# Vision tower on one core: first layer's turns between the embedding's last ticks, weights in parts, squares folded three times

## The diff under test

- The weights `WA` are made in four parts of six chunks, and TensorE waits for one part only before each of its first four groups. Their column means are no longer subtracted; GpSimd adds the columns up beside the stream, and VectorE puts the sums into the small map `cen_rest` that centres the product.
- VectorE folds the squares of a group with three additions in place of two, and TensorE multiplies one chunk of them by ones in place of two.
- The chain after a piece's last group has 17 steps in 11 ticks in place of 17.
- The first six turns of layer 0 run behind ticks 17, 18, 19, 21, 23 and 24, the others after the last tick; layer 0 leaves the loop. The load of its weights is issued behind the image's last, and its two maps are made at tick 16 in place of 5.

```diff
-CHAIN = 17
+CHAIN = ((0,), (1,), (2, 3), (4, 5), (6,), (7, 8), (9, 10), (), (12,), (13, 14), (15, 16))
+TOWER_TURN_BEHIND = {17: 0, 18: 1, 19: 2, 21: 3, 23: 4, 24: 5}
...
+def chain(tick):
+    for p in range(PIECES):
+        n = tick - GROUPS_P * (p + 1)
+        if 0 <= n < len(CHAIN):
+            for step in CHAIN[n]:
+                yield p, step
+
+def opening(tower_steps, skew):
+    turns = [[(t - skew * p, p) for p in range(PIECES) if 0 <= t - skew * p < tower_steps]
+             for t in range(tower_steps + skew * (PIECES - 1))]
+    for tick in range(GROUPS + len(CHAIN)):
+        yield tick, ()
+        if tick in TOWER_TURN_BEHIND:
+            yield None, turns[TOWER_TURN_BEHIND[tick]]
+    for turn in turns[len(TOWER_TURN_BEHIND):]:
+        yield None, turn
...
@@ SyncE
-                if g == 2:
-                    sp.dma_start(LW[:, :], d["layers"][0]).then_inc(w_layer, 16)
+            sp.dma_start(LW[:, :], d["layers"][0]).then_inc(w_layer, 16)
...
@@ TensorE
             def embed_group(g):
                 p, k = divmod(g, GROUPS_P)
+                if p == 0:
+                    pe.wait_ge(wa_step, 2 * k + 2)
...
             def embed_squares(g):
                 p, k = divmod(g, GROUPS_P)
-                if g == 2 * GROUPS_P:
-                    pe.wait_ge(ab_ready, 8)
-                pe.wait_ge(sq_sum, 2 * g + 2)
-                for c in (0, 2):
-                    for half in range(HALVES):
-                        last = nc.tensor.matmul(bank(p, 1)[rows(half), 0:NP], ones[:, 0:64], sqi[g % SQ_RING][:, half, c, :],
-                                                start=k == 0 and c == 0, stop=k == GROUPS_P - 1 and c == 2)
+                pe.wait_ge(sq_sum, 3 * g + 3)
+                for half in range(HALVES):
+                    last = nc.tensor.matmul(bank(p, 1)[rows(half), 0:NP], ones[:, 0:64], sqi[g % SQ_RING][:, half, 0, :],
+                                            start=k == 0, stop=k == GROUPS_P - 1)
                 last.then_inc(sq_psum, 1)
...
-            pe.wait_ge(wa_step, 3)
-            nc.tensor.matmul(B[7][:, 0:64], ones[:, :], SQ[:, 0, 0:64], start=True, stop=True).then_inc(colsum, 1)
-            pe.wait_ge(wa_step, 6)
-            for tick in range(GROUPS + CHAIN):
+            def embed_tick(tick):
                 if tick < GROUPS:
                     embed_group(tick)
+                if tick == GROUPS:
+                    pe.wait_ge(normed[0], 2)
+                    layer_maps(0, bank(0, 0), bank(0, 1))
...
+                if tick == 4:
+                    pe.wait_ge(wa_step, 2 * GROUPS_P + 2)
+                    nc.tensor.matmul(B[7][:, 0:64], ones[:, :], folded[:, 0, :], start=True, stop=True).then_inc(colsum, 1)
...
+            for tick, steps in opening(LAYER_STEPS, LAYER_SKEW):
+                if tick is not None:
+                    embed_tick(tick)
+                for step, p in steps:
+                    if p == 0 and step == 0:
+                        pe.wait_ge(ab_ready, 4)
+                    elif p == 0 and step == 3 + S0:
+                        pe.wait_ge(ab_ready, 8)
+                    layer_step(0, step, p, False)
+            layer_end(0, False)
+            with pe.Fori(1, LAYERS - 1) as i:
                 layer(i, False)
...
@@ VectorE
-            nc.vector.tensor_tensor(WA, raw_w, raw_w[:, :, DIM - 1:DIM].to_broadcast([128, CHUNKS, DIM]),
-                                    ALU.subtract).then_inc(wa_step, 1)
...
-            nc.vector.tensor_reduce(SQ[:, 0, 0:64], WA.rearrange("p c f -> p f c"), AX.X, ALU.add).then_inc(wa_step, 1)
-            dve.wait_ge(colsum, 1)
-            nc.vector.tensor_scalar(ZN[:, 1, 0:64], B[7][:, 0:64], 1.0 / FEATURES, None, ALU.mult).then_inc(wa_step, 1)
-            dve.wait_ge(wa_step, 4)
-            nc.vector.tensor_tensor(WA, WA, ZN[:, 1, 0:64].unsqueeze(1).to_broadcast([128, CHUNKS, 64]),
-                                    ALU.subtract).then_inc(wa_step, 1)
...
+            nc.vector.memset(WA[:, :, DIM - 1:DIM], 1.0)
+            for k in range(GROUPS_P):
+                at = slice(PER * k, PER * k + PER)
+                spread_over = lambda v: v.to_broadcast([128, PER, DIM - 1])
+                nc.vector.tensor_tensor(WA[:, at, 0:DIM - 1], raw_w[:, at, 0:DIM - 1], spread_over(raw_w[:, at, DIM - 1:DIM]),
+                                        ALU.subtract).then_inc(wa_step, 1)
+                dve.wait_ge(wa_step, 2 * k + 1)
+                nc.vector.tensor_tensor(WA[:, at, 0:DIM - 1], WA[:, at, 0:DIM - 1], spread_over(lnp[:, 0, at].unsqueeze(2)),
+                                        ALU.mult).then_inc(wa_step, 1)
...
                     nc.vector.tensor_tensor(sq[:, :, 0:3, :], sq[:, :, 0:3, :], sq[:, :, 3:6, :], ALU.add).then_inc(sq_sum, 1)
-                    dve.wait_ge(sq_sum, 2 * tick + 1)
+                    dve.wait_ge(sq_sum, 3 * tick + 1)
                     nc.vector.tensor_tensor(sq[:, :, 0, :], sq[:, :, 0, :], sq[:, :, 1, :], ALU.add).then_inc(sq_sum, 1)
+                    dve.wait_ge(sq_sum, 3 * tick + 2)
+                    nc.vector.tensor_tensor(sq[:, :, 0, :], sq[:, :, 0, :], sq[:, :, 2, :], ALU.add).then_inc(sq_sum, 1)
+                if tick == 3:
+                    centre_column_sums()
+                if tick == 5:
+                    sums_into_map()
...
```

More of the change, by code:

```diff
@@ L692, in build @@
         t_b1, t_wg, t_bg = topw[:, 512:520], topw[:, 520:536], topw[:, 536:552]
+        folded = NR[:, 2:4, :, :].rearrange("p q k n -> p (q k n)")[:, 0:CHUNKS // 2 * DIM] \
+            .rearrange("p (c f) -> p c f", c=CHUNKS // 2)
         raw_w = PH[:, :, :].rearrange("p m n -> p (m n)")[:, 0:CHUNKS * DIM].rearrange("p (c f) -> p c f", c=CHUNKS)
@@ L765, in embed_squares, with layer_maps @@
                 p, k = divmod(g, GROUPS_P)
-                if g == 2 * GROUPS_P:
-                    pe.wait_ge(ab_ready, 8)
-                pe.wait_ge(sq_sum, 2 * g + 2)
-                for c in (0, 2):
-                    for half in range(HALVES):
-                        last = nc.tensor.matmul(bank(p, 1)[rows(half), 0:NP], ones[:, 0:64], sqi[g % SQ_RING][:, half, c, :],
-                                                start=k == 0 and c == 0, stop=k == GROUPS_P - 1 and c == 2)
+                pe.wait_ge(sq_sum, 3 * g + 3)
+                for half in range(HALVES):
+                    last = nc.tensor.matmul(bank(p, 1)[rows(half), 0:NP], ones[:, 0:64], sqi[g % SQ_RING][:, half, 0, :],
+                                            start=k == 0, stop=k == GROUPS_P - 1)
                 last.then_inc(sq_psum, 1)
-            def layer_maps(i, logs, at):
+            def layer_maps(i, first, second):
                 pe.wait_ge(w_layer, 16 * i + 16)
-                if logs is not None:
-                    pe.wait_ge(rstd_ready[0], logs)
-                    pe.wait_ge(rstd_ready[1], logs)
                 for h in range(HEADS):
@@ L783, in layer_maps @@
                     hp = h // 2
-                    o = B[at + 2 * (h % 2)]
+                    o = second if h % 2 else first
                     nc.tensor.matmul(o[:, 64 * hp:64 * hp + 64], LW[r, L_Q + 128 * hp:L_Q + 128 * hp + 128],
@@ L796, in norm_all, with layer_step @@
                     pe_variance(pe, p, k, N)
-            def layer(i, last_layer):
-                pe.wait_ge(ab_ready, 8 * i + 8)
-                for step, p in wave(LAYER_STEPS, LAYER_SKEW):
+            def layer_step(i, step, p, last_layer):
                     if step in (0, 1):
@@ L817, in layer, with layer_end @@
                         if p == 2 and not last_layer:
-                            layer_maps(i + 1, 4 * i + 5, 1)
+                            pe.wait_ge(rstd_ready[0], 4 * i + 5)
+                            pe.wait_ge(rstd_ready[1], 4 * i + 5)
+                            layer_maps(i + 1, bank(0, 1), bank(1, 1))
                     else:
                         pe_variance(pe, p, 2 + 2 * i, N)
+            def layer(i, last_layer):
+                pe.wait_ge(ab_ready, 8 * i + 8)
+                for step, p in wave(LAYER_STEPS, LAYER_SKEW):
+                    layer_step(i, step, p, last_layer)
+                layer_end(i, last_layer)
+            def layer_end(i, last_layer):
                 pe.wait_ge(fvec_ready, i + 1)
@@ L856, in _ @@
                     last.then_inc(shift_psum, 1)
[L857 to L860, removed]
+                if tick == 4:
+                    pe.wait_ge(wa_step, 2 * GROUPS_P + 2)
+                    nc.tensor.matmul(B[7][:, 0:64], ones[:, :], folded[:, 0, :], start=True, stop=True).then_inc(colsum, 1)
+                for p, step in chain(tick):
                     if step == 1:
@@ L865, in _ @@
                     elif step == 6:
+                        if p == 0:
+                            pe.wait_ge(wa_step, 2 * GROUPS_P + 4)
                         pe.wait_ge(z_scaled, p + 1)
@@ L874, in _ @@
                         pe_variance(pe, p, 1, N)
```

(127 more changed lines are left out.)

## What the kernel has to compute

```python
def _L0_tok_ref(img, ...):
    x = img.reshape(Bsz, 3, GRID, P, GRID, P)
    x = x.transpose(0, 2, 4, 1, 3, 5).reshape(Bsz, NPATCH, PD)
    x = _ln(x, ln_p1_g, ln_p1_b) @ W_patch + b_patch
    x = _ln(x, ln_p2_g, ln_p2_b)
    x = jnp.concatenate([jnp.broadcast_to(cls, (Bsz, 1, DIM)), x], axis=1) + pos
    for i in range(DEPTH):
        h = _ln(x, attn_ln_g[i], attn_ln_b[i])
        q, k, v = jnp.split(h @ Wqkv[i], 3, axis=-1)
        a = jax.nn.softmax(jnp.einsum('bhqd,bhkd->bhqk', to_heads(q), to_heads(k)) * scale, axis=-1)
        o = jnp.einsum('bhqk,bhkd->bhqd', a, to_heads(v))
        x = x + o @ Wo[i] + bo[i]
        h = _ln(x, ff_ln_g[i], ff_ln_b[i])
        x = x + gelu(h @ W1[i] + b1[i]) @ W2[i] + b2[i]
    ...
```

## Where the time went without the edit

| | us |
|---|---|
| median of 3 runs | 677.34 (672.47 to 678.88) |
| the profiled execution, its own time | 675.57 |
| its span in the trace | 673.4 |
| mean granted TensorE clock in it | 0.939 |

### One profiled run, no edit

The page is one execution under the profiler, slowest core; times in us unless marked ns, Lnnn a source line. Parts: engine busy times, 40 slices in busy tenths (PEclk is TensorE's granted clock), DMA queues, the critical chain, the costliest instruction groups (busy, mean ns, idle before and its releaser), DMA issues.

```text
span 673.4 us, 21373 instructions
## 1 busy us (share of the span) xinstructions
PE 599.6 (89%) x9270; PEld 429.6 (64%) x9270; DVE 331.4 (49%) x711; ACT 397.4 (59%) x892; POOL 174.4 (26%) x238
## 2 busy tenths in 40 slices
PE   4999869988988988997689999996988989899996
PEld 3666547746756765773577777665766767675553
DVE  6567525326415523532266645669655376554200
ACT  3679646576567658657746957752444433443764
POOL 6000331202212112112622110147643355420000
PEclk9999969999999998999968999997888887877999
DMA  8999160000000000000000001000000000000000
GB/s 334 428 428 411 58 238 31 2 1 29 0 0 29 0 0 1 2 2 1 1 2 3 2 4 33 3 1 2 3 3 3 3 3 3 3 2 2 1 18 17
DMA packets 7184, 35.56 MB, mean 53 GB/s; under 512 B 3138, under 2 KB 3522, under 8 KB 4802
## 3 DMA queue, kind: packets, MB, share of 16 engines
q1 hardware_dynamic: 7106, 34.42, 12.9%
HBM read 33.86 MB, written 0.56 MB: 51 GB/s over the span
## 4 chain that ended last, share of the span: by engine, by line
PE 68%; DVE 12%; ACT 11%; issue 4%; POOL 3%; DMA 1%; ACTq 0%; SPq 0%; DVEq 0%; POOLq 0%
PE banks L433 7%; PE banks L759 7%; PE banks L419 5%; PE banks L513 4%; PE banks L345 4%; PE banks L279 4%; PE banks L312 4%; PE banks L565 3%; PE banks L399 3%; PE banks L1033 3%; PE banks L283 2%; PE banks L951 2%; PE banks L555 2%; PE banks L529 2%; PE banks L540 2%
## 5 line engine op out<-in xcount | busy, mean ns | idle before, releaser
L393 POOL TENSOR_TENSOR ES<-ES,stats 98x272 f32<-98x272 f32 x48 | 32.0, 667 | 148.8 <-DVE stats L389 148.6
L427 ACT COPY arena<-banks 128x272 f32<-128x272 f32 x96 | 33.0, 389 | 36.2 <-PE banks L419 35.9
L1512 POOL TENSOR_TENSOR arena<-arena,NR 128x544 f32<-128x544 f32 x32 | 40.2, 1258 | 51.5 <-DVE NR L1332 51.5
L1112 ACT ACTIVATE arena<-arena 128x3072 f32<-128x3072 f32 x16 | 43.9, 2762 | 16.2 <-DMA arena<-in_img 11.1
L419 PEld LDWEIGHTS banks<-PH,VT 32*64 32x64 f32 x1536 | 41.7, 135 | 15.6 <-issue 13.1
L759 PE MATMUL banks<-arena,VT 128*64 128x256 f32 x384 | 47.1, 398 | 2.3 <-DVE VT L1261 2.3
L513 PE MATMUL banks<-Z,arena 64*128 64x272 f32 x256 | 46.9, 480 | 2.5 <-DVE NR L1332 2.0
L419 PE MATMUL banks<-PH,VT 32*64 32x68 f32 x1536 | 48.5, 228 | 0.0
L299 DVE TENSOR_TENSOR NR<-banks,NR 128x272 f32<-128x272 f32 x36 | 15.9, 442 | 65.7 <-ACT NR L295 65.4
L279 PE MATMUL banks<-X,consts 128*128 128x272 f32 x104 | 34.0, 428 | 9.6 <-POOL X L1464 6.3
L312 PE MATMUL banks<-Z,AB 128*128 128x272 f32 x128 | 37.8, 419 | 4.1 <-POOL Z L306 2.9
(11 more groups left out here) (192 smaller groups left out, 1298.2 us busy)
## 6 DMA issues: line engine op xcount, KB each, us to landing
arena<-in_img SPq DMA_DIRECT2D x16, 1536.0 KB, 11.3
arena<-in_ff_r SPq DMA_DIRECT2D x1, 2064.0 KB, 11.8
LW<-in_layers SPq DMA_DIRECT2D x4, 483.5 KB, 3.4
arena<-in_rot_w SPq DMA_DIRECT2D x1, 1216.0 KB, 7.3
PH<-in_w_patch SPq DMA_DIRECT2D x1, 768.0 KB, 3.9
arena<-in_win_w SPq DMA_DIRECT2D x1, 704.0 KB, 4.1
out<-arena SPq DMA_DIRECT2D x8, 68.0 KB
arena<-in_top_w SPq DMA_DIRECT2D x1, 512.0 KB, 3.4
```

The lines of the kernel that those rows point to most:

```text
L393: nc.gpsimd.tensor_tensor(probs(p, half), probs(p, half), per_row(rc, p, half), ALU.mult).then_inc(probs_ready[p], 1)
L427: nc.scalar.copy(QO[:, p, j:IMG:4, :, :].rearrange("p s h t -> p s (h t)"), bank(p, j % 2)[:, 0:N].rearrange("p (s c) -> p s c", s=SETS)). ...
L1112: nc.scalar.activation(sqi[tick % SQ_RING], img[tick % RING], ACT.Square).then_inc(img_sq, 1)
L1512: nc.gpsimd.tensor_tensor(q, q, NR[:, p].rearrange("p k (i t) -> p k i t", t=T), ALU.add).then_inc(r_done[p], 1)
```

## On the chip

| | before | after |
|---|---|---|
| median | 675.14 us (4 runs, 672.47 to 678.88) | 667.57 us (4 runs, 663.72 to 669.98) |
| the profiled execution, its own time | 675.57 us | 669.94 us |
| its span in the trace | 673.4 us | 667.8 us |
| mean granted TensorE clock | 0.939 | 0.943 |

The account below looks back on a forecast made before the run. TensorE's waits bound the start, then image transfers and the fourth piece's chain latency. A stream gain of 8 to 9 us plus six overlapped turns put the seventh turn 19 to 20 us earlier, nothing later changing: 658 us, range 650 to 667.

Parts of the forecast that it names:

- a seventh turn at 89 us: Layer 0's turn in which the fourth piece joins: claimed near 69 + 20 = 89 us, 19 to 20 us earlier.
- The failed step in the overlap: Six turns, 11.6 us, hide in the fourth piece's chain idle time; its 19 us latency grows perhaps 1 to 2 us.
- The failed step at the end of the stream: Image's last group multiplied by about 69 us, its squares by about 73 us: 8 to 9 us gained.
- named as the next limit: ScalarE, with 2.76 us of squares a group plus chain steps, may hold the ticks back a few us.
- the image's transfers would set the pace: In the embedding stream, the image lands at one group in about 3.7 us, the last at about 66 us.
- all on the path: Halving the squares' product removes 16 x 0.43 = 6.9 us of TensorE, all on the critical path of the image stream.
- The other side: Denser TensorE gets clock 0.90, not 0.939, over the remaining 565 us: costs 25 us, ends at 682; slower given 0.02.

## Looking back

### Why the prediction had the direction right and the size too large

**The main cause.** The change gave 8.8 us (ratio 0.9869), of 9.6 us at the point where the fourth piece joins layer 0 (its first queries at 100.91 us, 110.53 before). 4.0 us of these are the shorter stream of the image (the last squares at 75.66 us instead of 79.68). 5.3 us are the overlap: with all of layer 0's turns moved behind the embedding again, that point stood at 106.19 us. The remaining 0.3 us is the chain in 11 ticks for 17 together with the turns' own difference (16.9 + 13.6 us against 17.5 + 13.4). The forecast was 19.7 us for the same stretch (a seventh turn at 89 us instead of 108.73): about 9 us from the stream and 10.7 us from the overlap. Each of the two brought about half of that, 4.0 and 5.6 us.

**The failed step in the overlap.** The prediction let the six turns hide in the idle time of the fourth piece's chain at a price of 1 to 2 us. They cost 6 us. From the last squares to the end of the fourth piece's first norm it took 25.2 us, where it takes 19.2 us with all turns behind the chain. The reason is the order of ScalarE's queue. A turn was placed between a product of the chain on TensorE and its reading on ScalarE, so ScalarE had to wait for the turn's queries (8.1 us in 5 waits) and copy them before it read a variance that was ready. This was shown by one change: with ScalarE's share of each turn one tick later, and nothing else altered, the same stretch took 19.7 us, 0.5 us longer than with the turns behind. The fourth piece's first queries came 5.5 us earlier, at 95.37 us in both traces of that kernel. A part of the 5.5 us came by way of TensorE's granted clock, which was 1.00 in place of 0.83 in 90 to 100 us; no run separates it. The kernel's ratio to the one before was 0.9762 (0.9727 to 0.9798); a first timing of it had given 0.9859 (0.9802 to 0.9917), so the two sets differ on the total.

The Trainium skill says in "TensorE: Matmul & The Clock Gate", in the table at its head, that the queues of ScalarE, VectorE and GpSimdE are strict FIFO. The trace agrees: the product of a variance was over at 86.65 us, and ScalarE read it only at 88.75, behind two copies before which it had stood idle for 2.11 us because their product was not there yet.

**The failed step at the end of the stream.** The prediction had the last group multiplied by 69 us and its squares by about 73 us, and then counted the fourth piece's chain from 69. The chain had been read as 19 us from the end of the last group's product (77.95 us) to layer 0 (97.15 us), with the squares' 1.73 us in it. In its own terms the squares now ended 4 us behind the group and no longer 1.73, so 2.3 us of the forecast gain were a slip in the sum. Another 2.7 us are the squares' real end, 75.66 us for 73. ScalarE, named as the next limit, came to the last group's square at 68.64 us, though the DMA engines were busy only for 0.69 of 60 to 70 us: 1.9 us of small steps of the chains stood between it and the square before (66.72 to 68.64). Behind it the second fold took 1.13 us, while GpSimd was at work too, instead of 0.70. That the image's transfers would set the pace was right on the whole: with the weights alone made as before the change (TensorE starting at 15.03 us) the last squares ended at 75.87 us, with two folds alone at 77.28, and with both undone, when TensorE held the stream, at 79.60, as before the change (79.68). The Trainium skill ("DMA: Bandwidth & Descriptors", Specifications) gives 435 GB/s as the ceiling of the fabric; this trace shows 428 to 430 GB/s from 20 to 60 us, so there was little left to win in the stream by that figure either.

**The size of the parts.** The 6.9 us of TensorE for the squares' product were called "all on the path", and then cut by the transfers. Taken back alone, the third fold cost 1.6 us at the last squares and 2.6 us at the point where the fourth piece joins (TensorE reached layer 0's maps later, and their copies stood ahead of the chain on ScalarE); the old weights alone cost 0.2 us and nothing; both together cost 3.9 and 3.4 us. The totals of these two single undoings (0.9877 and 0.9887) are not told apart from 0.9869.

**The other side.** The feared loss, a clock granted at 0.90 for the rest, did not come: the mean was 0.943, after 0.939. In the tail itself it was higher (0.83 in 90 to 100 us, 0.71 before), where TensorE was busy for 7.25 of the 10 us, 6.88 before. In 400 to 500 us it was 0.88, after 0.92. Behind the point where the fourth piece joins, the traced execution took 566.9 us, after 562.9. That is about what two traces of one kernel differ by (558.0 and 561.9 us, with ScalarE's share of the turns later), so neither a loss nor a gain is shown there.

### What to carry to other kernels

When work is slipped into the idle time of a latency chain, look at each engine's queue by itself: the inserted piece must not stand between a product of the chain and the engine that reads it. Shifting one engine's share by one step can be worth more than the overlap (here 5.5 us against 5.3). And when a stream is near its transfers' pace, two savings on the engine are not sized by their own terms: here losing one cost 0.2 us or 1.6 us at the stream's end and losing both 3.9, for 4 and 6.9 us of work.

### What the runs showed of the hardware

VectorE and GpSimd seem to hold one another up in the tail. In the changed kernel's timeline (start, duration, engine, line):

```profile
...
71.32 1.76 DVE L1333 TENSOR_TENSOR arena<-arena 128x1536 f32<-128x1536 f32 x1 [0.28 <-ACT arena L1158]
...
71.82 1.87 POOL L1562 TENSOR_TENSOR X<-NR,evec 128x256 f32<-128x256 f32 x1
...
73.11 1.12 DVE L1335 TENSOR_TENSOR arena<-arena 128x512 f32<-128x512 f32 x1
...
74.27 0.69 DVE L1337 TENSOR_TENSOR arena<-arena 128x512 f32<-128x512 f32 x1
...
83.08 0.74 POOL L1562 TENSOR_TENSOR X<-NR,evec 128x256 f32<-128x256 f32 x1
...
```

GpSimd's addition of the positions (L1562) takes 1.87 us while VectorE folds beside it, and 0.74 us at 83.08; VectorE's second fold (L1335) takes 1.12 us instead of 0.69. In both cases the longer instruction is the one that began second: the addition began inside the first fold (L1333), which kept its usual length, and the second fold began before the addition was over. No kernel was made to test it, so the contention is read from the times alone.
